# Cross attention of a two-layer decoder: the engine that scales the probabilities

**Profiler page.** How to read it: one execution, slowest core, us unless ns; L and a number is a source line. 1 busy time by engine, 2 the same in 40 slices (tenths; PEclk the granted TensorE clock), 3 DMA queues, 4 the chain that set the end, 5 groups by cost and what they waited for, 6 DMA issues and landing times. The chain is left out here.

```text
span 3369.5 us, 70775 instructions
## 1 busy us (share of the span) xinstructions
PE 2431.9 (72%) x30130; PEld 1512.9 (45%) x30131; DVE 1715.8 (51%) x2260; ACT 1246.2 (37%) x1744; POOL 378.6 (11%) x243
## 2 busy tenths in 40 slices
PE   5762188787667887088885796577777677777998
PEld 2322066677433444056663453355555533433443
DVE  4771722175635674311113434989989454774122
ACT  3662122346245654023332354333333243444232
POOL 1773000000001221300003100000000000321000
PEclk9875588798778998599998798665556588898999
DMA  3115154100110001500001233112110040000000
GB/s 122 75 75 151 31 116 102 64 1 1 37 32 0 0 1 74 189 27 28 28 28 50 86 139 135 52 44 68 44 45 18 20 131 16 0 1 0 13 19 19
DMA packets 200434, 175.26 MB, mean 52 GB/s; under 512 B 43120, under 2 KB 170688, under 8 KB 199648
## 3 DMA queue, kind: packets, MB, share of 16 engines
q1 hardware_dynamic: 197088, 162.79, 15.9%
q0 software_dynamic: 3072, 8.39, 0.8%
HBM read 101.90 MB, written 69.21 MB: 51 GB/s over the span
## 5 line engine op out<-in xcount | busy, mean ns | idle before, releaser
L1842 PE MATMUL moeC_ps_h<-moe_W,top_x_stream 128*128 x320 | 150.3, 613 | 44.3 <-ACT top_x_stream L1893 44.3
L399 PE MATMUL recB_ps_e<-recB_prod,recB_pick_head 128*32 128x224 f32 (+7 forms) x2048 | 128.2, 416 | 69.3 <-DVE recB_prod L625 66.1
L625 DVE TENSOR_TENSOR recB_prod<-recB_aq,recB_decayed 128x2048 f32<-128x2048 f32 (+14 forms) x120 | 163.6, 1363 | 16.4 <-DVE recB_decayed L619 1.0
L1941 DVE TENSOR_TENSOR top_x_stream<-moeC_ps_y,top_x_stream 128x256 f32<-128x256 f32 x40 | 17.0, 425 | 285.8 <-PE moeC_ps_y L1861 285.8
L1861 PE MATMUL moeC_ps_y<-moe_W,top_x_stream 128*128 x640 | 144.8, 379 | 2.6 <-ACT top_x_stream L1906 2.6
L450 PE MATMUL recB_ps_scan<-recB_R,recB_ZT 64*32 64x32 f32 x4096 | 102.3, 258 | 51.5 <-ACT recB_R L530 20.6
L1861 PEld LDWEIGHTS moeC_ps_y<-moe_W,top_x_stream 128*128 128x128 f32 x640 | 121.6, 190 | 35.9 <-issue 21.5
L399 PEld LDWEIGHTS recB_ps_e<-recB_prod,recB_pick_head 128*32 128x32 f32 x2048 | 76.3, 154 | 102.6 <-issue 84.7
L450 PEld LDWEIGHTS recB_ps_scan<-recB_R,recB_ZT 64*32 64x32 f32 x4096 | 92.2, 180 | 66.6 <-issue 52.2
L3097 PE MATMUL ffn_ps_h<-top_x_stream,later_w_fc 128*128 (+1 forms) x256 | 115.2, 604 | 5.0 <-ACTq L3136 5.0
L530 ACT ACTIVATE recB_R<-recB_ps_scan 64x512 f32<-64x512 f32 x128 | 70.3, 593 | 126.7 <-PE recB_ps_scan L437 126.6
(11 more groups left out here) (501 smaller groups left out, 5619.0 us busy)
## 6 DMA issues: line engine op xcount, KB each, us to landing
moe_W<-in_L_ffn_w SPq DMA_DIRECT2D x16, 1024.0 KB, 12.1
sorted_in<-top_zeros SPq DMA_DIRECT2D x1, 5120.0 KB, 26.9
top_x_stream<-sorted_in SPq DMA_DIRECT2D x40, 128.0 KB, 2.1
sorted_out<-top_x_stream SPq DMA_DIRECT2D x40, 128.0 KB, 1.7
top_x_stream<-in_x SPq DMA_DIRECT2D x1, 4096.0 KB
del_vb<-delA_vb SPq DMA_DIRECT2D x8, 512.0 KB, 2.7
del_q<-delA_y_q SPq DMA_DIRECT2D x8, 512.0 KB, 3.5
del_k<-delA_y_k SPq DMA_DIRECT2D x8, 512.0 KB, 4.3
```

The lines of the kernel that those rows point to most:

```text
L399: mm = nc.tensor.matmul(out[rows32(2 * odd + a)], pick_head[:, b, :], two[:, :, C2 * b + a, :, odd, 1:1 + CH - d], start=(b == 0), stop=(b ...
L625: nc.vector.tensor_tensor(out[:, :, :, 0:1 + L], both(aq_in[q][:])[:, :, :, d - 1:CH], decayed[:, :, 0:1 + L].unsqueeze(1).to_broadcast([P ...
L1842: mm = nc.tensor.matmul(ps_h[q][:, 512 * n:512 * n + 512], rowsT[:, q, c, :], W1[:, ds(e, 1), c, 512 * n:512 * n + 512].rearrange("p e f - ...
```

**Old kernel.**

| | before |
|---|---|
| median of 3 runs | 3359.01 us (3358.37 to 3365.65) |
| the profiled execution's own time | 3371.23 us |
| its span | 3369.5 us |
| PE busy | 2431.9 us, 72% |
| DVE busy | 1715.8 us, 51% |
| ACT busy | 1246.2 us, 37% |
| POOL busy | 378.6 us, 11% |
| POOL, line 1136, `xg` | 61.7 us in 32 instructions |
| POOL, line 1136, `xp` | 66.0 us in 32 instructions |

**Computes.**

```python
def _L0_xattn_ref(q, k, v, qln_g, qln_b, kvln_g, kvln_b, Wq, Wk, Wv, Wg, bg, Wo):
    qn = _layernorm(q, qln_g, qln_b)
    q_ = qn @ Wq.T
    kk = _layernorm(k, kvln_g, kvln_b) @ Wk.T
    vv = _layernorm(v, kvln_g, kvln_b) @ Wv.T
    ...                                   # 16 heads of 16 channels
    scores = jnp.einsum('bqhd,bkhd->bhqk', qh, kh) / np.sqrt(DHEAD)
    attn = jax.nn.softmax(scores, axis=-1)
    y = jnp.einsum('bhqk,bkhd->bqhd', attn, vh).reshape(b, lq, d)
    g = jax.nn.sigmoid(qn @ Wg.T + bg)
    return y * g @ Wo.T

x = _layernorm(x + _L0_xattn_ref(x, ctx_1024, ctx_1024, ...), axis=-1)
```

**Patch.** The loop of GpSimd that multiplies the exponentials by the inverse sums is taken out. VectorE does the same multiplication right behind each reciprocal, with the same wait for the buffer to be turned.

```diff
         @block.gpsimd
         def _(pool):
             ...
-            for g in range(TILES * CHUNKS):
-                pool.wait_ge(rinv_done, g + 1)
-                if g >= 2:
-                    pool.wait_ge(turned, g - 1)
-                nc.gpsimd.tensor_tensor(by_head(PN[:, g % 2, :]), by_head(E[:, g % 2, :]),
-                                        RIN[:, g % 2, :].unsqueeze(2).to_broadcast([P, HEADS, KEYS]),
-                                        ALU.mult).then_inc(norm_done, 1)
...
             def invert(n, k):
                 ...
                 nc.vector.reciprocal(RIN[:, k % 2, :], SUM[:, k % 2, :]).then_inc(rinv_done, 1)
+                dve.wait_ge(rinv_done, g + 1)
+                if g >= 2:
+                    dve.wait_ge(turned, g - 1)
+                nc.vector.tensor_tensor(by_head(PN[:, k % 2, :]), by_head(E[:, k % 2, :]),
+                                        RIN[:, k % 2, :].unsqueeze(2).to_broadcast([P, HEADS, KEYS]), ALU.mult).then_inc(norm_done, 1)
```

**Predicted.** No engine was full; a tile was taken as a ring of fixed-order hand-overs, with TensorE's long pauses ending on VectorE. 20 us ungated plus 4 gated minus 2 at stage ends made 22, taken as 20: 3379 us, range 3362 to 3393.

**After the run.** Run time went up by 1.6%.

| | before | after |
|---|---|---|
| median | 3360.62 us (4 runs, 3358.37 to 3365.65) | 3413.74 us (4 runs, 3404.16 to 3421.88) |
| profiled execution's own time, span | 3371.23, 3369.5 us | 3407.26, 3405.6 us |
| PE busy | 2431.9 us | 2455.2 us |
| DVE busy | 1715.8 us | 1784.0 us |
| POOL busy | 378.6 us | 249.8 us |

The kernel became slower by 53 us: the ratio is 1.0155, with a 95% interval of 1.012 to 1.019. The two stages took 18.1 and 36.7 us more between their first and their last reciprocal, 54.8 us together. The spans of the two profiled executions differ by only 36.1 us, because the rest of the kernel, which the change does not touch, happened to take 18.7 us longer in the profiled execution of the kernel before; most of that, 14.6 us, lies between the two stages.

What follows compares the result with a forecast made beforehand.

Steps and rivals of the forecast that it cites:

- Neither engine is full, and VectorE's queue counts because TensorE's pauses end on it.: Both stages: TensorE busy 197.57 of 236 and 127.55 of 160 us; query projection waits 1.94 us for a bank VectorE reads late.
- A multiplication costs VectorE 1.161 us.: VectorE's queue, both stages: each added multiplication takes 1.161 us undisturbed, so 4.64 us a tile, 64 multiplications in all.
- Two multiplications fall in front of the centring and the next maximum; the 2.55 us that VectorE has to spare there leave a delay of 0.7 us.: Ungated stage: VectorE's 2.55 us of slack absorbs part; variance and so the third chunk come an estimated 0.7 us later.
- 2.6 us a tile in the ungated stage.: Ungated stage: delays of 0.7, 1.16 and 0.7 us make some 2.6 us a tile, 20 us in 8 tiles.
- In the gated stage GpSimd's going gives the normalisation of x 1.6 us back, and 0.4 us a tile stay.: Gated stage: delays of about 2.3 us a tile, less 1.6 us returned and some slack, leave 4 us in all.
- TensorE's turning comes earlier, which takes 2 us off the sum.: TensorE's turning, which waited for GpSimd's longer instruction, comes earlier; for this the 22 us sum was taken as 20.

**Why the prediction was wrong.**

The main cause of the measured 53 us has two parts. The larger is VectorE's own time: the multiplications stand in front of the instructions that TensorE waits for. With TensorE kept near full clock by extra matmuls in both kernels, the changed one took 3373.5 us and the old one 3345.4 us, so this part is about 28 us (31 us by the two ratios, 1.0038 less 0.9947). The smaller part, some 22 to 25 us, is TensorE's clock: with the longer pauses it fell to the half level, 1.2 GHz, in places where it had run at 2.4 GHz, and the slow matmuls lay on the path. Extra matmuls in the pauses, with nothing else changed, gave the changed kernel 40 us and the old one 15 us.

The split is rough. Counted in the two cross-attention stages of one execution of each kernel it is 37 us for VectorE's time and 18 us for the clock. The first tile of each stage had no extra matmuls and stayed below full clock in both kernels, and two later tiles of the changed one ran at 0.95, so the larger part still holds a little of the clock's.

The prediction was 3379 us, with a range of 3362 to 3393 us, and 0.76 for slower; measured were 3413.7 us. The direction was right, the size not. Point by point:

- *Neither engine is full, and VectorE's queue counts because TensorE's pauses end on it.* Right. VectorE was busy for 74% of the ungated stretch after the change (118 of 160 us), and the pause before the second query projection, which it ends, grew from 1.94 to 4.38 us.
- *A multiplication costs VectorE 1.161 us.* Nearly: 1.225 us, 78 us in all and not 74.
- *Two multiplications fall in front of the centring and the next maximum; the 2.55 us that VectorE has to spare there leave a delay of 0.7 us.* This is the step that failed: it put the cost of the slower clock at nothing. It held TensorE's matmuls between the two places at their old length. The delayed square and the later probabilities gave TensorE pauses of 2.25 and 0.34 us, and the variance behind them took 3.75 us where 1.88 us is the full-clock length. The third chunk's scores came later by as much as VectorE did, and VectorE's pause stayed at 2.4 to 3.1 us: nothing was absorbed. With TensorE's pauses filled, VectorE's fell to 0.72 us, and the tile took 30.2 us instead of 34.2 us. The row from which the prediction took TensorE's pause of 1.94 us showed the cost that it left out: the query projection behind it took 3.42 us, where 1.88 us is the full-clock length.
- *2.6 us a tile in the ungated stage.* Measured 5.6 us (28.6 to 34.2 us) as the kernel runs, and 3.2 us (27.0 to 30.2 us) at full clock. The missing term was mainly the clock: of the 5.6 us, 3.6 us are longer matmuls and 2.0 us longer pauses. The hand-overs were also put somewhat too low: near full clock the whole stage lost 26.3 us, where the prediction had 20.
- *In the gated stage GpSimd's going gives the normalisation of x 1.6 us back, and 0.4 us a tile stay.* The gift came: 2.766 to 1.218 us, and the pause before the query projections shrank from 3.5 to 2.8 us. At full clock a gated tile cost 0.7 us more, and the whole stage near full clock 10.7 us, where the prediction had 4. As the kernels are, the pause before the second gate projection grew from 0.68 to 1.99 us, and that projection went from 1.98 to 3.68 us. The stage lost 18.1 us. Of that, 3.8 us are its first tile alone (30.31 against 26.55 us), which the prediction had not looked at; what made it longer was not tried.
- *TensorE's turning comes earlier, which takes 2 us off the sum.* It did not pay. The pause before the fourth chunk's turning was 1.83 us in the old kernel's timeline and 2.25 us after. With only one head of sixteen scaled, and so hardly any time added to VectorE, the turning still waited 1.0 to 1.2 us for ScalarE's copy out of the single PSUM buffer, and the whole kernel took 3356.3 us, 0.3% less than the kernel before, which took 3366.5 us beside it. The gated stage then took 8.6 us less than in the old kernel and the ungated one 7.5 us more, at a granted clock of 0.85 to 0.87. The new order and waits by themselves are thus not what cost 53 us, though they cost the ungated stage something, and a nearly free scaling would have gained little.

Moving the second chunk's multiplication behind the value products shortened TensorE's pause in the ungated stage from 4.4 to 3.6 us, yet an ungated tile stayed at 34.0 us; the kernel took 3404.7 us, where the old one took 3366.5 us beside it. A part of that pause taken away did not bring back the clock. In the gated stage it did: the pause before the query projections fell from 2.84 to 1.89 us, in three of four tiles they took 3.67 instead of 5.37 us, and the stage gained 6.3 us.

In each of the last four full ungated tiles of the changed kernel the granted clock was 0.80, with the variance and the second query projection at the half level each time. The Trainium skill, "TensorE: Matmul & The Clock Gate", section "HAM oscillation — how this bites in real kernels", describes a loop whose TensorE waits for a transfer in every round and is thrown back to the half clock in every round; the trace agrees in the repetition, with waits for VectorE in place of transfers.

What stays open: why the variance kept the full clock behind one pause of 1.83 us in most tiles of the kernel before and lost it behind two of 1.21 and 0.83 us in the kernel with one head scaled, and why a pause of the same length costs the clock in one tile and not in another. How much of the two parts falls to each single multiplication was not tried, apart from the second chunk's.

**What to carry to other kernels.**

When an engine's queue gets longer, first list the pauses of TensorE that end on that queue, and price the matmuls behind each of them twice, at their present length and at that of the half clock; the slack that was to absorb the new work is computed from the first and may not be there with the second. If a pause can't be removed, harmless matmuls into a free PSUM bank are worth a try: fitted to the pauses they gave 15 us to the old kernel and 40 us to the changed one, and overfilled by a few microseconds a tile only some 5 and 14 us (by the ratios). GpSimd at 1.90 us a multiplication, beside a VectorE that TensorE waits for, was the better place here, by 53 us, than VectorE at 1.22 us.

**What the runs showed of the hardware.**

- Pauses of TensorE of about 2 us were often, but not always, followed by matmuls at the half level. In the changed kernel the gate projection took 3.60 to 3.68 us behind 1.99 us in four neighbouring tiles, and the variance 3.75 us behind 2.25 and 0.34 us. With these pauses filled they took 1.95 and 1.96 us. With the second chunk's multiplication moved, the same pause of 1.99 us was followed by a gate projection of 3.32, 2.73, 2.40 and 1.99 us. In the kernel before, the second query projection took 3.42, 1.98, 3.78 and 3.57 us in four neighbouring tiles, each time behind 1.94 or 1.95 us. The length of the pause alone does not tell what it costs.
- VectorE and GpSimd held each other up when VectorE read two operands from SBUF. In the gated stage of the kernel before, GpSimd began 0.14 us earlier, and VectorE's normalisation took 2.83 instead of 1.22 us:

```profile
1144.53 1.90 POOL L1136 TENSOR_TENSOR xg_PN<-xg_E,xg_RIN 128x1024 f32<-128x1024 f32 x1 [3.33 <-DVE xg_RIN L1492]
1144.67 2.83 DVE L1390 TENSOR_TENSOR top_x_stream<-xg_XC,xg_rstd 128x1024 f32<-128x1024 f32 x1 [0.22 <-ACT xg_rstd L1297]
```

  In the ungated stage VectorE began 0.16 us earlier, and GpSimd took 2.75 instead of 1.90 us:

```profile
2952.61 1.16 DVE L1390 TENSOR_TENSOR top_x_stream<-xp_XC,xp_rstd 128x1024 f32<-128x1024 f32 x1
2952.77 2.75 POOL L1136 TENSOR_TENSOR xp_PN<-xp_E,xp_RIN 128x1024 f32<-128x1024 f32 x1 [4.55 <-DVE xp_RIN L1492]
```

  The Trainium skill, "SBUF — State Buffer", section "Who interferes with whom", calls the port pair that the two share an exclusive lock, held by whoever comes first; the trace agrees, since VectorE ended about 1.1 us after GpSimd did (1147.50 against 1146.43), nearly the whole of its own length, and GpSimd 1.75 us after VectorE in the other case (2955.52 against 2953.77).
- A 128x512 fp32 matmul took 0.89 to 0.99 us at full clock (7.13 us for 8, 2.84 us for 3, 1.98 us for 2), and shows as two rows of the trace.
